# Per-batch weight gather instead of a resident table, and a last pair of groups summed in PSUM

**Profile.** The page is one execution under the profiler, slowest core; times in us unless marked ns, Lnnn a source line. Parts: engine busy times, 40 slices in busy tenths (PEclk is TensorE's granted clock), DMA queues, the critical chain, the costliest instruction groups (busy, mean ns, idle before and its releaser), DMA issues.

```text
span 68.7 us, 1754 instructions; the slowest of 8 cores (66.6 to 68.7 us)
## 1 busy us (share of the span) xinstructions
PE 58.0 (84%) x726; PEld 51.3 (75%) x726; DVE 26.2 (38%) x51; ACT 22.6 (33%) x41; POOL 9.9 (14%) x20
## 2 busy tenths in 40 slices
PE   0999906999999999999999999999999999956000
PEld 0999806999989979978996997899699697624000
DVE  0101003001002176429417732951672673826940
ACT  5100000336626613631661463166146143130000
POOL 5703800220500500230050013000000000000000
PEclk9999996589999999999999999999999999999955
DMA  0029998999999999999979999999999998594594
GB/s 0 2 81 403 315 292 297 349 316 327 353 281 264 353 298 315 311 244 281 246 271 383 224 408 417 335 355 398 360 347 345 329 339 322 227 366 149 200 382 181
DMA packets 9287, 20.04 MB, mean 292 GB/s; under 512 B 1216, under 2 KB 1216, under 8 KB 9152
## 3 DMA queue, kind: packets, MB, share of 16 engines
q1 hardware_dynamic: 8640, 17.84, 79.1%
q0 software_dynamic: 640, 2.10, 8.8%
HBM read 11.54 MB, written 8.39 MB: 290 GB/s over the span
## 4 chain that ended last, share of the span: by engine, by line
PE 74%; DMA 13%; DVE 4%; ACT 1%; SPq 1%; DVEq 1%; issue 1%
PE y_ps L146 47%; DMA w_sb<-w_dram 13%; PE z_ps L184 13%; PE part_ps L162 12%; PE bxt_ps L174 3%; DVE x_sb L266 3%; ACT y_sb L229 1%; DVEq L48 1%; DVE bxt_sb L260 1%; SPq L114 1%; SPq L116 1%; DVE w_res L252 0%; ACT part_sb L235 0%; PE y_ps L184 0%; DVEq L252 0%
## 5 line engine op out<-in xcount | busy, mean ns | idle before, releaser
L146 PE MATMUL y_ps<-w_res,x_sb 128*128 128x128 f32 x256 | 33.9, 288 | 2.4 <-DVE w_res L252 2.4
L146 PEld LDWEIGHTS y_ps<-w_res,x_sb 128*128 128x128 f32 x256 | 31.5, 200 | 4.5 <-DVE w_res L252 2.6
L229 ACT ACTIVATE y_sb<-y_ps 128x512 f32<-128x512 f32 x32 | 19.1, 597 | 27.9 <-PE y_ps L146 27.9
L266 DVE TENSOR_TENSOR x_sb<-z_ps,y_sb 128x512 f32<-128x512 f32 x30 | 18.8, 683 | 11.5 <-PE z_ps L184 10.9
L294 POOL DMA_INDIRECT ab_sb<-ab_dram,rows x8 | 7.7, 964 | 30.7 <-PE y_ps L146 27.5
L184 PE MATMUL z_ps<-bxt_sb,ab_sb 32*128 32x256 f32 x120 | 9.2, 400 | 0.6 <-DVE bxt_sb L260 0.6
L162 PE MATMUL part_ps<-y_sb,ab_sb 128*16 128x128 f32 x256 | 8.9, 274 | 0.3 <-ACT y_sb L229 0.3
L162 PEld LDWEIGHTS part_ps<-y_sb,ab_sb 128*16 128x16 f32 x256 | 6.1, 96 | 3.0 <-issue 2.0
L193 PE MATMUL z_ps<-ident 128*128 128x128 bf16 x70 | 6.7, 288 | 1.8 <-POOL ident L303 1.8
L193 PEld LDWEIGHTS z_ps<-ident 128*128 128x128 bf16 x70 | 6.6, 135 | 1.8 <-POOL ident L303 1.8
L260 DVE TENSOR_TENSOR bxt_sb<-bxt_ps,half 128x256 f32<-128x256 f32 x8 | 3.4, 424 | 10.5 <-PE bxt_ps L174 10.5
(11 more groups left out here) (10 smaller groups left out, 1.7 us busy)
## 6 DMA issues: line engine op xcount, KB each, us to landing
x_sb<-x_dram SPq DMA_DIRECT2D x32, 256.0 KB, 6.6
z_dram<-x_sb SPq DMA_DIRECT2D x20, 256.0 KB, 4.0
z_dram<-x_sb SPq DMA_DIRECT2D x6, 512.0 KB, 11.0
w_sb<-w_dram SPq DMA_DIRECT2D x1, 1024.0 KB, 8.8
ab_sb<-ab_dram,rows POOLq DMA_INDIRECT x8, 7.1
ids<-ids_dram SPq DMA_DIRECT2D x1, 8.0 KB, 5.0
```

The lines of the kernel that those rows point to most:

```text
L146: mm = nc.tensor.matmul(y_ps[n % 2][:, c * P:(c + 1) * P], x_sb[b][:, k * P:(k + 1) * P], w_res[b % 2][:, :], start=True, stop=True)
L229: nc.scalar.activation(y_sb[n // GROUPS][:, group(n)], y_ps[n % 2][:, :], ACT.Copy).then_inc(y_copied, 1)
L266: nc.vector.tensor_tensor(x_sb[b][:, group(n)], z_bank(b, j)[:, :], y_sb[b][:, group(n)], ALU.add).then_inc(z_ready, 1)
```

**Old kernel.**

| | before |
|---|---|
| time, median of 3 | 72.12 us (71.78 to 73.67) |
| profiled execution | 70.81 us, span of the slowest core 68.7 us |
| TensorE (PE) busy | 58.0 us, 84% of the span |
| PE waits | 2.4 for the first w_res, 1.8 for the identity at the start, 0.6 for bxt_sb, 0.4 for part_sb, 0.3 for y_sb |
| VectorE (DVE), ScalarE (ACT), GpSimd (POOL) busy | 26.2, 22.6, 9.9 us |
| DMA | 20.04 MB, mean 292 GB/s; busy share 0.94 to 1.03 from 9 to 60 us |
| table of W | issued at 1.65 us, 8.8 us to landing |
| row numbers made from ids | at 5.89 us |
| last 1 MB of stores | most of it from 65.0 to 67.8 us at about 382 GB/s |

**Task.**

```python
def reference(x, itok_B_0_15, itok_B_4_50, L0_cond_weights, L1_cond_A, L1_cond_B):
    # x (64, 128, 2048) f32; weights (16, 128, 128); A (64, 2048, 16); B (64, 16, 2048)
    W = L0_cond_weights[itok_B_0_15]
    x = x + einsum('bct,bcd->bdt', x, W)
    Bx = einsum('bni,bri->bnr', x, L1_cond_B[itok_B_4_50])
    return x + einsum('bnr,bor->bno', Bx, L1_cond_A[itok_B_4_50])
```

**Modification.** Each core no longer loads the table of W: GpSimd gathers the 64 KB of one batch's W by an indirect DMA from row numbers, the first two batches' at the start, batch b's when the products of batch b-2 have ended. The ids come in one transfer with the first quarter of batch 0's x. VectorE adds the identity to the gathered tile behind the adds of the iteration instead of ahead of them. In the last batch, `main_again` repeats the products of the last two groups into their PSUM banks with `update` summed on top of them, and ScalarE copies these two groups to the output buffer; VectorE adds only the first two. The order of the last batch on TensorE changes with it.

```diff
--- before.py
+++ after.py
@@ -21,11 +21,11 @@
 Z_PIECES = (2, 2, 2, 4, 4, 4, 4, 4)
 GATHERS_AHEAD = 2
 X_IN_FLIGHT = 2
-ADDS_BEFORE_SPREAD = (0, 4, 4, 4, 4, 4, 3, 3)
-
-
-def build(nc, x, ids_in, w, ab, out):
-    BATCHES, C = x.shape[0], w.shape[0]
+ADDS_BEFORE_SPREAD = (0, 4, 4, 4, 4, 4, 3, 4)
+
+
+def build(nc, x, head, w, ab, out):
+    BATCHES, C = x.shape[0], w.shape[1]
     T = x.shape[1] // C
     CHUNKS = T // P
     CPG = BANK // P
@@ -56,9 +56,12 @@
             return ctx.enter_context(nc.semaphore(name))
 
 
-        x_sb = [sb(f"x_sb{b}", [P, T]) for b in range(BATCHES)]
+        IDS = 2 * BATCHES
+        head_sb = sb("head_sb", [P, IDS + T])
+        x_sb = [head_sb[:, IDS:IDS + T]] + [sb(f"x_sb{b}", [P, T]) for b in range(1, BATCHES)]
+        ids = head_sb[:, 0:IDS].bitcast(I32)
         y_sb = [sb(f"y_sb{b}", [P, T]) for b in range(BATCHES)]
-        w_sb = sb("w_sb", [P, w.shape[1]])
+        w_sb = [sb(f"w_sb{b}", [P, C]) for b in range(BATCHES)]
 
         ab_sb = [sb(f"ab_sb{b}", [P, 2, CHUNKS * R]) for b in range(BATCHES)]
         w_res = [sb(f"w_res{s}", [P, C]) for s in range(2)]
@@ -67,7 +70,6 @@
         ident = sb("ident", [P, P])
         spread = sb("spread", [P, P])
         half = sb("half", [P, HALVES])
-        ids = sb("ids", [P, 2 * BATCHES], I32)
         lane = sb("lane", [P, 2 * BATCHES], I32)
         rows = sb("rows", [P, 2 * BATCHES], I32)
 
@@ -76,10 +78,10 @@
         part_ps = psum("part_ps")
         bxt_ps = psum("bxt_ps")
 
-        ids_loaded = sem("ids_loaded")
+        head_loaded = sem("head_loaded")
         x_loaded = [[sem(f"x_loaded{b}_{i}") for i in range(x_pieces(b))] for b in range(BATCHES)]
         ab_loaded = [sem(f"ab_loaded{b}") for b in range(BATCHES)]
-        w_loaded = sem("w_loaded")
+        w_loaded = [sem(f"w_loaded{b}") for b in range(BATCHES)]
         z_stored = sem("z_stored")
         cleared = sem("cleared")
         part_cleared = sem("part_cleared")
@@ -98,12 +100,16 @@
         bxt_ready = sem("bxt_ready")
         z_summed = sem("z_summed")
         z_ready = sem("z_ready")
+        z_copied = sem("z_copied")
 
         def group(n):
             return slice(n % GROUPS * BANK, (n % GROUPS + 1) * BANK)
 
+        def on_y(b, j):
+            return b == LAST and j >= QUADS - SPARE
+
         def z_bank(b, j):
-            return y_ps[j % 2] if b == LAST and j >= QUADS - SPARE else z_ps[j]
+            return y_ps[j % 2] if on_y(b, j) else z_ps[j]
 
         block = ctx.enter_context(nc.Block())
 
@@ -113,23 +119,26 @@
                 cols = slice(i * T // x_pieces(b), (i + 1) * T // x_pieces(b))
                 sp.dma_start(x_sb[b][:, cols], block_of(x, b, i, x_pieces(b))).then_inc(x_loaded[b][i], 16)
 
-            sp.dma_start(ids[:, :], ids_in.broadcast_to((P, 2 * BATCHES))).then_inc(ids_loaded, 16)
-            load_x(0, 0)
-            sp.dma_start(w_sb[:, :], w).then_inc(w_loaded, 16)
+            sp.dma_start(head_sb[:, 0:head.shape[1]], head).then_inc(head_loaded, 16)
             for b in range(BATCHES):
                 for i in range(1 if b == 0 else 0, x_pieces(b)):
                     if b >= X_IN_FLIGHT:
                         sp.wait_ge(x_loaded[b - X_IN_FLIGHT][x_pieces(b - X_IN_FLIGHT) - 1], 16)
                     load_x(b, i)
-            stores = 0
+            def store_z(b, i):
+                cols = slice(i * T // Z_PIECES[b], (i + 1) * T // Z_PIECES[b])
+                sp.dma_start(block_of(out, b, i, Z_PIECES[b]), x_sb[b][:, cols]).then_inc(z_stored, 16)
+
             for b in range(BATCHES):
-                pieces = Z_PIECES[b]
-                for i in range(pieces):
-                    cols = slice(i * T // pieces, (i + 1) * T // pieces)
-                    sp.wait_ge(z_ready, b * GROUPS + (i + 1) * GROUPS // pieces)
-                    sp.dma_start(block_of(out, b, i, pieces), x_sb[b][:, cols]).then_inc(z_stored, 16)
-                    stores += 1
-            sp.wait_ge(z_stored, 16 * stores)
+                for i in range(Z_PIECES[b]):
+                    if b == LAST and i >= QUADS - SPARE:
+                        break
+                    sp.wait_ge(z_ready, b * GROUPS + (i + 1) * GROUPS // Z_PIECES[b])
+                    store_z(b, i)
+            for i in range(SPARE):
+                sp.wait_ge(z_copied, i + 1)
+                store_z(LAST, GROUPS - SPARE + i)
+            sp.wait_ge(z_stored, 16 * sum(Z_PIECES))
 
         @block.tensor
         def _(pe):
@@ -137,7 +146,9 @@
                 b, g = divmod(n, GROUPS)
                 if g == 0:
                     pe.wait_ge(w_res_ready, b + 1)
-                if g * x_pieces(b) % GROUPS == 0:
+                if n == 0:
+                    pe.wait_ge(head_loaded, 16)
+                elif g * x_pieces(b) % GROUPS == 0:
                     pe.wait_ge(x_loaded[b][g * x_pieces(b) // GROUPS], 16)
                 if n >= 2:
                     pe.wait_ge(y_copied, n - 1)
@@ -146,6 +157,14 @@
                     mm = nc.tensor.matmul(y_ps[n % 2][:, c * P:(c + 1) * P], x_sb[b][:, k * P:(k + 1) * P],
                                           w_res[b % 2][:, :], start=True, stop=True)
                 mm.then_inc(y_summed, 1)
+
+            def main_again(n, chunks):
+                b, g = divmod(n, GROUPS)
+                pe.wait_ge(y_copied, n + 1)
+                for c in chunks:
+                    k = g * CPG + c
+                    nc.tensor.matmul(y_ps[n % 2][:, c * P:(c + 1) * P], x_sb[b][:, k * P:(k + 1) * P],
+                                     w_res[b % 2][:, :], start=(c == 0), stop=False)
 
             def project(n):
 
@@ -184,7 +203,8 @@
                         mm = nc.tensor.matmul(z_bank(b, j)[:, i * HALVES * P:(i + 1) * HALVES * P],
                                               ab_sb[b][quad, 1, i * P:(i + 1) * P],
                                               bxt_sb[b % 2][quad, :, :].rearrange("p h d -> p (h d)"),
-                                              start=True, stop=True, tile_position=(j * QUAD, 0))
+                                              start=not on_y(b, j), stop=not on_y(b, j) or i == PER_QUAD - 1,
+                                              tile_position=(j * QUAD, 0))
                         if i == PER_QUAD - 1:
                             mm.then_inc(z_summed, 1)
 
@@ -207,19 +227,23 @@
                 main(b * GROUPS + 3)
                 if b >= 1:
                     sum_parts(b - 1)
-            main(LAST * GROUPS)
+            n = LAST * GROUPS
+            main(n)
             update(LAST - 2)
             project_all(LAST - 1)
-            main(LAST * GROUPS + 1)
+            main(n + 1)
             sum_parts(LAST - 1)
-            main(LAST * GROUPS + 2)
-            project(LAST * GROUPS)
-            project(LAST * GROUPS + 1)
+            main(n + 2)
             update(LAST - 1)
-            main(LAST * GROUPS + 3)
-            project(LAST * GROUPS + 2)
-            project(LAST * GROUPS + 3)
+            project(n)
+            project(n + 1)
+            project(n + 2)
+            main(n + 3)
+            main_again(n + 2, range(CPG))
+            project(n + 3)
+            main_again(n + 3, range(CPG // 2))
             sum_parts(LAST)
+            main_again(n + 3, range(CPG // 2, CPG))
             update(LAST)
 
         @block.scalar
@@ -240,16 +264,17 @@
                 if b >= 1 and g == (0 if b == LAST else 1):
                     copy_part(b - 1)
             copy_part(LAST)
+            for j in range(QUADS - SPARE, QUADS):
+                act.wait_ge(z_summed, LAST * GROUPS + j + 1)
+                nc.scalar.activation(x_sb[LAST][:, group(j)], z_bank(LAST, j)[:, :], ACT.Copy).then_inc(z_copied, 1)
 
         @block.vector
         def _(dve):
             def add_identity(b):
-                expert = dve.value_load(ids[0:1, b:b + 1], min_val=0, max_val=w.shape[1] // C - 1)
-                if b == 0:
-                    dve.wait_ge(w_loaded, 16)
+                dve.wait_ge(w_loaded[b], 16)
                 if b >= 2:
                     dve.wait_ge(y_summed, (b - 1) * GROUPS)
-                nc.vector.tensor_tensor(w_res[b % 2][:, :], w_sb[:, bass.ds(expert * C, C)], ident[:, :],
+                nc.vector.tensor_tensor(w_res[b % 2][:, :], w_sb[b][:, :], ident[:, :],
                                         ALU.add).then_inc(w_res_ready, 1)
 
             def spread_bxt(b):
@@ -271,21 +296,21 @@
             nc.vector.tensor_reduce(half[:, :], ident[:, :].rearrange("p (j h r) -> p h j r", j=QUADS, h=HALVES),
                                     AX.XY, ALU.add).then_inc(half_ready, 1)
             dve.wait_ge(lane_ready, 1)
-            dve.wait_ge(ids_loaded, 16)
-            nc.vector.scalar_tensor_tensor(rows[:, :], ids[:, :], P, lane[:, :], ALU.mult, ALU.add).then_inc(rows_ready, 1)
+            dve.wait_ge(head_loaded, 16)
```

(25 more changed lines are left out.)

**After the run.** The edit cost 10.6% of the run time.

The change made the kernel slower: 78.87 us median against 71.95 us, a ratio of 1.106 (95% interval 1.099 to 1.112). The profiled execution took 78.85 us with a span of 77.1 us on its slowest core, 8.4 us more than the 68.7 us of before. The prediction had 73.9 us (71.8 to 76.0): right in direction, far too small in size. The ratio, and the times compared in the experiments, leave out executions in which the cores of one die show a lower granted clock and a longer span than the others, or which lie over 1.5% above the fastest of the same kernel.

What follows compares the result with a forecast made beforehand. It took three places to decide: when the first W is in place, whether later ones come in time, and the tail. 72.1 + 0.8 + 0.3 + 0.7 = 73.9 us, range 71.8 to 76.0.

Steps and rivals of the forecast that it cites:

- A gather of 64 KB takes 4.5 us, as it is a quarter of the 256 KB one: Front and middle: W's 64 KB gather estimated to land in 4.5 us, where one of 256 KB takes 6.3 to 8.8.
- the sum: Whole kernel: 72.1 us before, plus 0.8 front, 0.3 middle and 0.7 tail, giving 73.9 us.
- TensorE starts 0.8 us later, and that is the cost of the front: Front: first W in place at 11.5 us, TensorE starting about 0.8 us later, none of it given back.
- The later gathers mostly fit, 0.3 us: Middle: later W gathers of 4.5 to 5.5 us mostly fit 5.7 us of room; 0.3 us allowed, batch 2 tightest.
- The tail loses 0.7 us: Tail: last bxt about 1.0 us later through repeated products, last 1 MB still taking 2.7 us; 0.7 us lost.
- a gather of over 6 us, which stalls each of six batches: Middle: the slow side of the forecast, W landing too late in six batches; no chance of its own given.

**Why the prediction was right in direction and wrong in size.**

**Main cause.** All but the last two W's now come by a gather that lands 5.5 to 7.6 us after its issue, because the 16 DMA engines are already full of loads of x and stores; on idle queues the same gather takes 2.8 us. The first W is thus in place later than the table was, and TensorE, the engine that sets the time, loses 4.0 us by it, in the wait and in the lower clock that follows; later W's are asked for one batch ahead, about 6.1 us, which is as long as the landing takes, and that costs 3.1 us more. With each later W asked for after the first group of the batch two ahead instead of after its last, the kernel took 74.93 us instead of 78.02; with the tail of before put back as well, 75.17; the kernel before took 71.17 in that job. These three parts, 4.0, 3.1 and -0.2 us, make up the whole difference of 6.9 us. The 4.0 are what is left, and not an edit of their own; by the median core 3.6 of them are there when batch 0's last group is copied.

**Direction: right.** The prediction argued that a small gather has no earlier landing than the 1 MB table, and that nothing lost at the front is given back, since TensorE has no other idle time. Both hold.

**"A gather of 64 KB takes 4.5 us, as it is a quarter of the 256 KB one": wrong.** This step carried the sum. In the changed kernel the gathers of W landed after 6.2 us by the median of the slowest core (2.7 to 7.6), those of A and B, four times as large, after 7.0. With SyncE's loads of x held back until the first W had landed, the same gather took 2.8 us. The size was not what the 6.3 to 8.8 us of the 256 KB gathers stood for; the other traffic was. In the changed kernel the last three gathers of W went out when all loads of x had landed (38.2 us). The one issued at 39.08 us, beside stores that kept the DMA engines' busy share at 1.00 from 39 to 44 us, took 7.6 us; the other two, with a share of 0.54 and 0.51 while they were on their way, took 3.7 and 2.7 us. The trace between 20 and 22 us, while a gather of W issued at 17.66 us was on its way until 24.7 us, shows how the engines were shared (packets, MB, share of 16 engines):

```profile
q1 hardware_dynamic: 331, 0.61, 86.9%
q0 software_dynamic: 20, 0.05, 18.8%
```

q1 holds the loads and stores, q0 the gathers. By the Trainium skill, "DMA: Bandwidth & Descriptors", in "Queues, rings and completion order", each DMA engine takes turns between the queues that have work, a packet at a time. This stretch does not show equal turns: 20 packets to 331 while q0 had a gather outstanding. From 19 to 20 us they come near it, with 56 to 49, and over the whole flight, 17.6 to 24.7 us, it was 168 to 914. The measurement decides here. Whether the gather's packets stood ready all that time, or were themselves slow in coming under load, the trace does not say and no run tried; so the load on the DMA engines is shown as the cause, and the place of the wait is not.

**"TensorE starts 0.8 us later, and that is the cost of the front": wrong, 4.0 us.** Three errors met. The rows were made at 4.48 us, not at 6.5, since the first transfer of 264 KB landed in 3.6 us on this core where the broadcast of the ids had taken 5.0 on the slowest core of before; the gather was 2 us slower than estimated; so the start came out at 11.89 us, near the 11.8 of the sum, by two errors that cancel. But it was held against 10.95 us, the start of one core. The eight cores of before start at 9.04 to 10.95 us, with a median of 9.65, and those of after at 11.65 to 12.70, with a median of 12.02: 2.4 us. And the sum had no term for the clock. After the longer idle time the 32 records of batch 0 took 5.3 to 6.2 us on the cores of the changed kernel. With early gathers, the old tail and 130 products on the identity instead of 70, all eight cores needed 3.9 to 4.0 us for them, core 0 from a start at 11.71; with 70 products it was 5.6 us by the median. So 1.6 us of the front are the lower clock in batch 0. The two of these cores that kept the full clock and lost nothing later had spans of 68.3 and 68.6 us, against 71.5 on the median core with 70, which puts the whole effect of staying busy near 3 us; two more cores with full clock came to 70.4 and 70.3 us, and what the part beyond 1.6 consists of is open. The later start costs less than the 2.2 us by which these two cores began after the median core of before, since the cores of before lost time behind their earlier start: from the first product to the last bxt they took 49.8 to 51.1 us, these two 49.4. Two cores of before, the slowest, lost it by the clock (batch 0 in 5.5 us, mean clock 0.84 from 9 to 20 us); the six others kept a clock of 1.00 there and waited 0.2 to 1.0 us in all, in part for x and the second W. By the Trainium skill, "TensorE: Matmul & The Clock Gate", in "Part 1: The HAM clock gate", the array runs at 1.2 GHz after idling and at 2.4 GHz when it has been busy; this case's rows agree, with a mean granted clock of 0.69 to 0.84 from 9 to 20 us on the cores of the changed kernel, where TensorE had idled 3 to 5 us, and 1.00 on core 0 with 130 products, which idled 0.65 us.

**"The later gathers mostly fit, 0.3 us": wrong, 3.1 us.** The room was read rightly: 5.7 us between the end of the products that trigger the gather and the time at which W is needed. A landing of 6.2 us by the median, and up to 7.6, does not fit. Batch 2, which was named as having the least room, was the worst: TensorE waited 2.56 us on the slowest core, and then took 3.51 us instead of 2.05 us for its first 16 records at the lower clock. The case that the prediction put down as the far side, "a gather of over 6 us, which stalls each of six batches", is what happened, though two or three batches were stalled and not all six: after a stall the stores and loads have thinned out, and a late batch gives the next gather its time. That VectorE now adds the identity behind its other adds costs TensorE no wait: with W gathered early, no wait for w_res is left but the first.

**"The tail loses 0.7 us": wrong, no loss could be measured (-0.2 us).** The repeated products do put the last bxt later in the last batch, by 0.8 us (from the copy of batch 6's last group to the last bxt 10.97 us instead of 10.17), as the sum had it with 1.0. What was missed is that the rest gets shorter: from the last bxt to the end 6.94 us with the new tail against 7.42 with the old one, both with early gathers, medians of eight cores. The slowest core of before, from which the sum was read, happened to have 6.82 us there, the shortest of its eight. Times of the kernels with and without the new tail, 74.74 to 75.43 and 74.66 to 75.59 us, overlap.

**What to carry over.**

In these runs a gather's landing time followed the load on the DMA engines and hardly its bytes (64 KB: 2.8 us idle, 6.2 us under load; 256 KB: 7.0 us under load), so price a small gather by the large one that the trace shows, and issue it at least one such landing, plus reserve, ahead of its use; here buffers were free and the earlier issue gave 3.1 us back. A TensorE that idles before its first product pays twice, for the wait and for the clock. A quiet queue is no cure by itself: with the loads of x held back for the first W, the first product began near 8 us instead of 12, and the kernel still took 78.9 us, since x then came late. Read a start or a tail on all cores: the slowest core of one execution can be the latest at the front and the quickest at the end.

**What was not expected of the hardware.**

- As the first transfer in the queue, a load of 264 KB with long rows landed in 2.8 to 3.6 us on the eight cores of the changed kernel, and the broadcast of 8 KB of ids in short rows, in the kernel before, in 2.9 to 3.1 us on four cores and 5.0 to 5.3 us on the other four. So 33 times the bytes took no longer. What splits the cores is open.
- A gather of 64 KB landed within 2.8 us of its issue on empty queues and after 6.5 us on full ones, while the time that GpSimd itself was busy with it stayed at 1.1 us.
- With 130 products on the identity at the start, two to four of eight cores, always in pairs of neighbours (2 and 3, 4 and 5, 6 and 7), ran long. In the profiled execution cores 2 to 5 show a granted clock of 0.81 from 20 to 60 us although TensorE was not idle then, and spans of 76.8 to 77.3 us, against 68.3 to 70.4 us of the other four. On core 5 it reads 0.81 in the stretch from 20 to 30 us and in that from 30 to 60 us alike; whether it changed between the two levels within them these rows can't show. What brings it about is open.
